# A quantized AdaLN feed-forward kernel on one core: hidden tiles kept in SBUF, gate weights turned by TensorE, and the bias of y added to x by GpSimd

**Profile.** How to read it: one execution, slowest core, us unless ns; L and a number is a source line. 1 busy time by engine, 2 the same in 40 slices (tenths; PEclk the granted TensorE clock), 3 DMA queues, 4 the chain that set the end, 5 groups by cost and what they waited for, 6 DMA issues and landing times.

```text
span 1759.4 us, 20008 instructions
## 1 busy us (share of the span) xinstructions
PE 1677.4 (95%) x7488; PEld 755.8 (43%) x7488; DVE 1145.8 (65%) x1065; ACT 708.0 (40%) x482; POOL 42.3 (2%) x25
## 2 busy tenths in 40 slices
PE   7899679999999999999999999999599999999999
PEld 3343334444444444444444444444244444444444
DVE  5887858565566555598888888888545445445543
ACT  3465501222122122387778787777212112112110
POOL 0000000000000000000000000000000000000000
PEclk9899889999999999999999999999799999999999
DMA  9999726634654554387777777777737546455652
GB/s 340 316 373 374 252 96 221 216 135 165 204 168 172 173 197 158 135 280 258 244 256 255 257 242 259 254 259 260 286 122 290 205 168 268 191 224 205 235 209 104
DMA packets 101776, 397.00 MB, mean 226 GB/s; under 512 B 11058, under 2 KB 20066, under 8 KB 72562
## 3 DMA queue, kind: packets, MB, share of 16 engines
q1 hardware_dynamic: 93250, 379.85, 61.5%
q10 hardware_dynamic: 8496, 16.78, 2.6%
HBM read 238.69 MB, written 157.90 MB: 225 GB/s over the span
## 4 chain that ended last, share of the span: by engine, by line
PE 81%; DMA 6%; DVE 5%; issue 3%; SPq 2%; ACT 1%; POOL 0%; POOLq 0%; ACTq 0%; DVEq 0%
PE psum L1174 19%; PE psum L1176 19%; PE psum L1175 19%; PE psum L1226 7%; PE psum L1228 6%; PE psum L1227 6%; DMA arena<-up_scr 4%; PE psum L1126 2%; PE psum L1113 2%; DVE arena L1048 1%; DVE hq_mem L1060 1%; DMA arena<-s_scr 1%; DMA w_hi<-down_w 1%; SPq L279 1%; ACT arena L640 1%
## 5 line engine op out<-in xcount | busy, mean ns | idle before, releaser
L1174 PE MATMUL psum<-arena,w_hi 128*128 128x512 f16 x1536 | 582.8, 379 | 17.2 <-POOL w_lo L466 17.2
L1175 PE MATMUL psum<-arena,w_hi 128*128 128x512 f16 x1536 | 582.7, 379 | 0.0
L1176 PE MATMUL psum<-arena,w_lo 128*128 128x512 f16 x1536 | 582.7, 379 | 0.0
L555 ACT ACTIVATE arena<-psum 128x2048 f32<-128x2048 f32 x95 | 178.1, 1875 | 413.4 <-PE psum L1176 413.4
L1226 PE MATMUL psum<-w_hi,hq_mem 128*128 128x512 f16 x752 | 285.1, 379 | 3.6 <-DVE hq_mem L1053 3.6
L1227 PE MATMUL psum<-w_lo,hq_mem 128*128 128x512 f16 x752 | 285.0, 379 | 0.0
L1228 PE MATMUL psum<-w_hi,hq_mem 128*128 128x512 f16 x752 | 285.0, 379 | 0.0
L640 ACT ACTIVATE arena<-arena,K 128x2048 int16<-128x2048 f32 x48 | 96.1, 2002 | 392.8 <-DMA arena<-up_scr 386.6
L858 DVE TENSOR_REDUCE gmax<-arena 128x2048 f32 (+1 forms) x48 | 109.7, 2286 | 199.0 <-ACT arena L555 199.0
L1174 PEld LDWEIGHTS psum<-arena,w_hi 128*128 128x128 f16 x1536 | 150.4, 98 | 198.9 <-POOL w_lo L466 17.5
L1176 PEld LDWEIGHTS psum<-arena,w_lo 128*128 128x128 f16 x1536 | 150.4, 98 | 181.7 <-issue 0.8
(11 more groups left out here) (146 smaller groups left out, 1208.6 us busy)
## 6 DMA issues: line engine op xcount, KB each, us to landing
gate_scr<-arena SPq DMA_DIRECT2D x48, 1024.0 KB, 4.6
arena<-gate_scr SPq DMA_DIRECT2D x48, 1024.0 KB, 7.6
arena<-up_scr SPq DMA_DIRECT2D x48, 1024.0 KB, 7.7
up_scr<-arena SPq DMA_DIRECT2D x47, 1024.0 KB, 4.8
hq_mem<-x_in SPq DMA_DIRECT2D x32, 1024.0 KB, 9.3
arena<-g_scr SPq DMA_DIRECT2D x48, 512.0 KB, 5.3
hq_mem<-xT_in SPq DMA_DIRECT2D x16, 1024.0 KB, 10.4
out<-hq_mem ACTq DMA_DIRECT2D x15, 1024.0 KB, 5.2
```

The lines of the kernel that those rows point to most:

```text
L555: nc.scalar.activation(raw[m % 2], half1[m % 2], ACT.Copy).then_inc(done[m % 2], 1)
L1174: T.matmul(half[m % 2][:, o, :], hi, ah, start=(kt == 0), stop=False)
L1175: T.matmul(half[m % 2][:, o, :], hi, al, start=False, stop=False)
L1176: last = T.matmul(half[m % 2][:, o, :], lo, ah, start=False, stop=(kt == HK - 1))
```

**Timings so far.**

- time, median of 3 runs: 1759.12 us (1758.51 to 1763.64)
- profiled execution: 1761.33 us, span 1759.4 us
- TensorE (PE) busy: 1677.4 us (95%)
- VectorE (DVE) busy: 1145.8 us (65%)
- ScalarE (ACT) busy: 708.0 us (40%)
- GpSimd (POOL) busy: 42.3 us (2%)
- TensorE wait before the first gate product: 17.2 us, ended by GpSimd (L466)
- first gate product starts: 232.46 us
- moved by DMA: 397.00 MB, mean 226 GB/s

**Task.**

```python
def _L0_cond_ref(hidden, profile_ids, down_w, down_b, up_w, up_b, ln_g, ln_b):
    ...
    z = jax.nn.relu(jnp.einsum('bsh,bhk->bsk', hidden, Wd) + bd)
    y = hidden + jnp.einsum('bsk,bkh->bsh', z, Wu) + bu
    mu = jnp.mean(y, axis=-1, keepdims=True)
    var = jnp.mean(jnp.square(y - mu), axis=-1, keepdims=True)
    return (y - mu) * jax.lax.rsqrt(var + EPS) * g + b

def _L0_ffn_ref(x, w_gate, w_up, w_down):
    ...
    x = act_qdq(x)
    up = act_qdq(x @ lpbq_dequant(w_up).T)
    gate = act_qdq(x @ lpbq_dequant(w_gate).T)
    sig = fixed_qdq_u16(jax.nn.sigmoid(gate))
    gate = act_qdq(gate * sig)
    o = act_qdq(gate * up)
    return o @ lpbq_dequant(w_down).T
```

**Modification.**

- h is written in place into 16 tiles of SBUF, one for each batch, into which the transposed x is loaded first. The store to HBM and the reload in the gate stage are gone, and the rounding to integers of batches 2 to 15 is done in the first five chunks of the gate stage.
- The gate weights are quantized in their natural order, in three parts. TensorE transposes their high and low f16 parts (96 transposes of 128x128) into PSUM during batches 6 to 8, and ScalarE copies them out in 12 pieces. Up and down weights keep their slices, which are made from the second pair of gate batches on.
- The bias of y is no longer split in three and multiplied with ones. Its row is loaded, broadcast to 128 partitions, and GpSimd adds it to x in four operations a batch. VectorE's add waits for these too.
- x has three buffers in place of four. The loops of the condition stage are written out, and the last stage takes its batches from 0 up.

```diff
-    h_scr = nc.dram_tensor("h_scr", (B - 2, P, TILE), F32).ap()
-    s_scr = nc.dram_tensor("s_scr", (3, P, NS), F32).ap()
-    r_scr = nc.dram_tensor("r_scr", (3, P, NS), F32).ap()
+    s_scr = nc.dram_tensor("s_scr", (2, P, NS), F32).ap()
+    r_scr = nc.dram_tensor("r_scr", (2, P, NS), F32).ap()
     gate_scr = nc.dram_tensor("gate_scr", (NCH, P, CH), F32).ap()
     up_scr = nc.dram_tensor("up_scr", (NCH, P, CH), F32).ap()
-    b_scr = nc.dram_tensor("b_scr", (upb.shape[0], PARTS, H), BF16).ap()
...
-        w_hi = sb("w_hi", [P, 3 * NSL, SL], F16)
-        w_lo = sb("w_lo", [P, 3 * NSL, SL], F16)
-        hq_mem = sb("hq_mem", [P, B * TILE // 2], F32)
-        arena = sb("arena", [P, 15872], F32)
+        hmem = sb("hmem", [P, (4096 + B * TILE * 4) // 4], F32)
+        wg_hi = sb("wg_hi", [P, NSL, SL], F16)
+        wg_lo = sb("wg_lo", [P, NSL, SL], F16)
+        arena = sb("arena", [P, 12352], F32)
         ident = sb("ident", [P, P], F32)
-        ones = sb("ones", [PARTS, P], BF16)
+        ident16 = sb("ident16", [P, P], F16)
...
+        xin = [mem3(arena, p * 8192, ST, H) for p in R3]
+        wdn = [mem3(arena, 24576 + p * 2048, HK, KB) for p in R3]
+        wup = [carve(arena, 30720 + p * 2048, H, F32) for p in R3]
+        bup = [carve(arena, 36864 + p * 2048, H, F32) for p in R3]
...
+            def load_x_in(b):
+                sp.dma_start(xin[b % 3], x[b].rearrange("(t p) h -> p t h", p=P)).then_inc(in_x[b % 3], 16)
+                row = upb[bass.ds(profile(b), 1)].partition_broadcast(P).rearrange("r a n -> r (a n)")
+                sp.dma_start(bup[b % 3], row).then_inc(in_b[b % 3], 16)
...
+            load_xT(0)
             sp.wait_ge(ids_in, 16)
-            load_wd(0, 0)
-            load_col(0, 0)
-            load_z(1, 1)
-            sp.wait_ge(bias_ok, 1)
-            sp.dma_start(b_scr, bias_part[:, :, :]).then_inc(bias_out, 16)
-            load_x_in(0, 0)
-            load_y(0, 0, True)
-            load_z(2, 2)
-            load_col(1, 1)
-            load_y(1, 1)
-            load_x_in(1, 1)
-            load_col(2, 2)
-            load_z(3, 3)
-            load_x_in(2, 2)
-            load_y(2, 2)
+            load_wd(0)
+            load_col(0)
+            load_xT(1)
+            load_wd(1)
+            load_x_in(0)
+            load_y(0)
+            load_xT(2)
+            load_wd(2)
+            load_col(1)
+            load_y(1)
+            load_x_in(1)
+            load_col(2)
+            load_xT(3)
+            load_x_in(2)
+            load_y(2)
             load_blocks(0, 0)
-            load_y(3, 3)
-            load_col(3, 3)
-            load_x_in(3, 3)
-            sp.wait_ge(z_act, 1)
-            load_z(4, 0)
-            sp.wait_ge(y_done, 4)
-            load_y(4, 0)
-            step(0, 0)
-            step(1, 1)
-            spill_scales(0, [0], 32)
-            step(2, 2)
-            load_slice(0)
-            with sp.Fori(0, 2) as i:
-                step(4 * i + 3, 3)
-                step(4 * i + 4, 0)
-                step(4 * i + 5, 1)
-                step(4 * i + 6, 2)
-                sp.wait_ge(prep_lo, i + 1)
-                load_slice(i + 1)
-            step(11, 3, yz_left=False)
-            load_slice(NSL - 1, prep_g, prep_g_in)
-            step(12, 0, x_left=False, yz_left=False)
-            step(13, 1, x_left=False, yz_left=False)
+            load_col(3)
+            sp.wait_ge(z_done, 1)
+            load_wd(3)
+            for b in range(B):
+                if b + 3 < B:
+                    sp.wait_ge(y_done, 4 * b + 4)
+                    load_y(b + 3)
+                if b + 4 < B:
+                    if b + 4 == 10:
+                        sp.wait_ge(prep_w, NG)
+                    if b + 4 in (11, 12):
+                        sp.wait_ge(part_tr, 4 * (b - 5))
+                    if b + 4 == 13:
+                        sp.wait_ge(prep_lo, NG)
+                    load_xT(b + 4)
+                    load_wd(b + 4)
+                if b + 3 < B:
+                    sp.wait_ge(tr_done, 4 * b + 4)
+                    load_x_in(b + 3)
+                if b + 4 < B:
+                    sp.wait_ge(h_evac, 4 * b + 4)
+                    load_col(b + 4)
             sp.wait_ge(y_done, 4 * B)
...
+            for m in range(6):
+                gate_chunk(0, m)
+                if m == 4:
+                    sp.wait_ge(hq_ok, 11)
+                    load_blocks(1, 1)
+            for m in range(6):
+                gate_chunk(1, m)
+                if m == 0:
+                    load_blocks(1, 2)
+                if m == 3:
+                    spill_scales()
+                    sp.wait_ge(hq_ok, B)
+                    load_slice(0)
...
+            def part_lower(p):
+                pool.wait_ge(prep_hi, p + 1)
+                wait(pool, part_tr, 4 * (p - 1))
+                nc.gpsimd.tensor_tensor(part_lo[p % 2], nat[0][p], part_hi[p % 2], ALU.subtract).then_inc(prep_lo, 1)
...
+            def add_bias(b):
+                r = b % 3
+                pool.wait_ge(in_x[r], 16 * (b // 3) + 16)
+                pool.wait_ge(in_b[r], 16 * (b // 3) + 16)
+                for t in range(ST):
+                    nc.gpsimd.tensor_tensor(xin[r][:, t, :], xin[r][:, t, :], bup[r], ALU.add).then_inc(bias_ok, 1)
+            for b in range(B):
+                add_bias(b)
+                if b == 3:
+                    all_max(smax_ok, 1, k("smax0"), k("sall0"), sall_ok)
+                if b + 1 in part_at:
+                    part_lower(part_at[b + 1])
             all_max(hm_ok, 1, k("hm"), k("hma"), hma_ok)
...
+            def part_upper(p):
+                act.wait_ge(prep_w, p + 1)
+                wait(act, part_tr, 4 * (p - 1))
+                nc.scalar.activation(part_hi[p % 2], nat[0][p], ACT.Copy).then_inc(prep_hi, 1)
+            def evac_part(p):
+                for n in range(4):
+                    dst = (wg_hi, wg_lo)[n // 2][:, 2 * (n % 2):2 * (n % 2) + 2, p * GP:(p + 1) * GP]
+                    act.wait_ge(part_tr, 4 * p + n + 1)
+                    nc.scalar.activation(dst, ptr16[n], ACT.Copy).then_inc(part_evac, 1)
...
+            for b in range(1, B - 1):
+                relu(b + 1)
+                if b in part_at:
+                    evac_part(part_at[b])
+                evac_h(b - 1)
+                std(b)
+                norm(b)
+                if b + 2 in part_at:
+                    part_upper(part_at[b + 2])
...
+            def part_quant(p):
+                def blocks(v):
+                    return v.rearrange("p (b e) -> p b e", e=BLK)
+                def scale(v):
+                    return v[:, p * 64:(p + 1) * 64].unsqueeze(2).to_broadcast([P, 64, BLK])
+                wait(dve, prep_w, p)
+                V.tensor_tensor(blocks(part_q), blocks(nat[0][p]), scale(nat_r[0]), ALU.mult).then_inc(prep_q, 1)
+                dve.wait_ge(prep_q, p + 1)
+                V.tensor_tensor(blocks(nat[0][p]), blocks(part_q), scale(nat_c[0]), ALU.mult).then_inc(prep_w, 1)
...
                 def add(t):
+                    dve.wait_ge(bias_ok, 4 * b + t + 1)
                     dve.wait_ge(y_done, 4 * b + t + 1)
                     V.tensor_tensor(xin[r][:, t, :], psum[:, py[t % 2], :], xin[r][:, t, :], ALU.add).then_inc(y_added, 1)
...
-            def quant_h(j, src=hin):
-                if src is hin:
-                    dve.wait_ge(hin_in, 16 * j - 16)
-                V.tensor_scalar(hq[:, bass.ds(j * TILE, TILE)], src, k("rh"), None, ALU.mult).then_inc(hq_ok, 1)
+            def quant_h(j):
+                if j > 0:
+                    dve.wait_ge(hq_ok, (j - 1) // 2 + 1)
+                V.tensor_scalar(hq[:, j * TILE:(j + 1) * TILE], hT[j].rearrange("p k n -> p (k n)"),
+                                k("rh"), None, ALU.mult).then_inc(hq_ok, 1)
...
-            def y_mm(i, o):
-                b, s, r = 4 * i + o, o % 2, o % 4
-                pe.wait_ge(in_y[r], 32 * (i + o // 4) + 32)
+            def y_mm(b):
+                s, r = b % 2, b % 3
+                pe.wait_ge(in_y[r], 16 * (b // 3) + 16)
                 pe.wait_ge(z_act, b + 1)
                 for t in range(ST):
-                    if not (isinstance(b, int) and 4 * b + t < 2):
-                        pe.wait_ge(y_added, 4 * b + t - 1)
-                    T.matmul(psum[:, py[t % 2], :], ones[:, :], bup[r], start=True, stop=False)
+                    wait(pe, y_added, 4 * b + t - 1)
                     T.matmul(psum[:, py[t % 2], :], zsb[s][:, t * P:(t + 1) * P], wup[r],
-                             start=False, stop=True).then_inc(y_done, 1)
-            def transposes(i, o):
-                b, r = 4 * i + o, o % 4
+                             start=True, stop=True).then_inc(y_done, 1)
...
+            def part_transposes(p):
+                pe.wait_ge(prep_lo, p + 1)
+                for n in range(4):
+                    src = (part_hi, part_lo)[n // 2][p % 2]
+                    for a in range(2):
```

(137 more changed lines are left out.)

365 lines of the change are left out of this document (133 added, 232 removed).

**Outcome.** Change in run time: +0.4%.

The changed kernel takes 1769.27 us (median of 12 runs, 1765.91 to 1771.38), against 1760.96 us (median of 12 runs) of the kernel before in the same comparison: ratio 1.004, 95% interval 1.003 to 1.0051. It is slower by 0.4%. Its profiled execution took 1768.29 us, with a span of 1766.5 us. The first gate product starts at 238.95 us in place of 232.46 us, 6.5 us of the 7.1 us by which the spans differ.

The account below looks back on a forecast made before the run. TensorE was taken to set the pace of the condition stage, the only part to change with the step out of it. Gains of 8 + 7 = 15 us, less about 1 us, gave 1745 us, range 1733 to 1758.

Parts of the forecast that it names:

- Its frame: Whole kernel: TensorE does the same products from the first gate product on, so only the condition stage and step out change.
- 9 of 17 us: Condition stage: at most 1.3 us in each of 13 steady batches, 17 us, of which the forecast took 8 us.
- forecast to cost 1 us: Ahead of the first batch: GpSimd's bias add costs about 1 us, a third of the 3.08 us operation.
- Without its two waits a batch is 9.4 us of VectorE's work: Steady condition batches, 10.68 us: without VectorE's idle 0.62 and 0.68 us for products, 9.4 us of its work remain.
- 8 of 17 us are left: Condition stage: 8 us gained of 17, since weight parts tie TensorE, ScalarE and VectorE together in batches 6 to 8.
- The price of the transposes: Condition stage: the 96 new transposes cost TensorE 12 us at most, by the price of the f32 ones.
- 7 us come back at the step into the gate stage: Step into gate stage: TensorE's wait for GpSimd's low weight part, from 225.35 to 232.41 us, goes, giving back 7 us.
- A load wait or two is spared: Loads: fewer stores and broadcasts should spare a load wait or two; no size given, left out of the sum.
- The strongest way to slower: Condition stage: x's three-buffer load loop with GpSimd's adds costs 2 us in 13 batches, 26 us, giving 1770 us; slower 0.09.

**Why the prediction was wrong.**

The forecast was 1745 us and faster; measured were 1769.27 us and slower by 0.4%. Its frame held: what lies behind the first gate product changed by 0.6 us in all (1527.55 in place of 1526.94 us), and the matter lies in the condition stage, where that product moved from 232.46 to 238.95 us.

**The main cause has two parts.** The new way of making the gate weights crowds their work into five batches, which grew by 26.5 us, where the forecast took off 9 of 17 us for it. And GpSimd's bias adds, forecast to cost 1 us, hold VectorE back and cost 19.0 us, more than the bias products that they replace. In sum the first gate product comes 6.5 us later: the new gate weights cost 6.8 us more there than the old ones, the adds 3.9 us more than the bias products, and what is left of the change, h in SBUF among it, then gives 4.2 us back. The 4.2 us are only what is left over (6.8 + 3.9 - 6.5), and they stand if the costs add up, which was not tried. The differences of 6.8, 3.9 and 4.2 us come from single executions and are not firm; by the medians the adds cost 6.5 us more than the bias products. The full costs, 30.4, 23.6, 19.0 and 15.1 us, are clear of the spread.

- **Gate weights.** With their making left out altogether the first gate product starts at 208.50 us in the new kernel and at 208.82 us in the old one. So they cost 30.4 and 23.6 us. The old slices cost almost nothing inside batches 3 to 8 (57.6 us with them, 56.0 without), where two of their eight VectorE operations fell. They were paid for afterwards: 10.4 us from batch 15 to the gate stage, where TensorE waited 17.2 us for the last slice's low part (7.1 us at that place without slices), and 11.8 us in batches 8 to 15, where the chain of work of the kernel before holds two long waits for loads:

```profile
131.35 15.21 DMA w_hi<-down_w
...
183.87 15.97 DMA arena<-s_scr
```

The new parts cost 84.1 - 53.6 = 30.5 us in batches 3 to 8. VectorE's work on them is about the same as before, 6.9 + 7.8 = 14.7 us against 7.0 + 7.0 = 14.0 us. But it comes as two operations in each of three batches in a row, 4.9 us a batch, where a slice had put one of 1.75 us in a batch and VectorE had only 1.3 us a batch to spare. These three batches took 16.6 us longer than before and the two behind them 10.0 us. There ScalarE's copies lie on the chain of work: TensorE's transposes of y waited for the copies of the weights out of PSUM, 6.2 us in all, one wait 5.6 us long. How the 30.5 us fall to VectorE, ScalarE, GpSimd's low parts and TensorE's clock was not tried; all of it was left out at once.
- **The bias.** With the bias product put back and all else as changed, the kernel took 1763.86 us, no different from before (ratio 0.9994 to 1.0017), with the first gate product at 235.07 us; without any bias it took 1749.12 us, with that product at 219.93 us. The bias product thus cost 15.1 us and the adds cost 19.0 us. Of these, 12.5 us are lost even when GpSimd does as many, somewhat shorter operations on data that nobody uses (the first gate product started at 232.44 in place of 219.93 us): they are VectorE being held, not waiting for a result. Set against each other the adds and the bias products differ by stretch. Against the kernel with the bias product they cost 7.5 us in batches 3 to 8 and won 4.0 us in batches 8 to 15.

Point by point:

- *Without its two waits a batch is 9.4 us of VectorE's work.* Right: with the bias left out a steady batch took 9.2 to 9.3 us, against 10.7 us before. With the adds it was 9.9 us (69.1 / 7). The forecast priced the adds as 1 us ahead of the first batch and took them to be free beside VectorE. That step failed. Three small operations went from 0.16 us each to means of 0.67, 0.44 and 0.71 us, which alone is 8.1 + 4.5 + 8.8 = 21.4 us more of VectorE's time over 16 batches.
- *VectorE quantizes as many gate elements as before, and the parts tie the engines together in batches 6 to 8, so 8 of 17 us are left.* This is the step that failed most. The amount was right, and the place was not asked after: quantizing falls in batches 3 to 5, the transposes in 6 to 8, and the five batches from 3 to 8 took 26.5 us more than before, not a few less. The price of the transposes was no trouble: forecast at 12 us at most, they kept TensorE busy for 5.8 us. The clock took a share instead. The granted clock of TensorE, whose two levels are 1.2 and 2.4 GHz, had a mean of 0.82 of the upper one there, in place of 0.96. TensorE stood still for 7.37 us, and the four y products behind that took 3.78 us, where four took 1.88 us at the upper level:

```profile
75.33 1.88 PE L1115 MATMUL psum<-arena 128*128 128x512 f32 x4
...
84.57 3.78 PE L1115 MATMUL psum<-arena 128*128 128x512 f32 x4 [7.37 <-DVE arena L751]
```

The same 3.78 us came at 99.46 and 116.84 us, behind waits of 4.17 and 3.75 us. As an estimate from these rows the clock accounts for 3 x 1.9 = 5.7 of the 26.5 us.
- *7 us come back at the step into the gate stage.* Right in mechanism: TensorE started right behind the activations. The whole way from batch 15 to the first gate product fell by 9.9 us.
- *A load wait or two is spared, left out of the sum.* This term was put at nothing and was worth much: batches 8 to 15 took 85.1 us before and 69.1 us after. Of the 16.0 us, 11.8 went in the old kernel too when the slices were not made (73.3 us).
- *The strongest way to slower, three buffers of x with GpSimd's adds behind them, 1770 us.* The time came out at that, but not for that reason. In the new kernel no wait of VectorE was ended by an add, and in the old kernel, with its four buffers, the adds alone, with the bias row broadcast for them, made it slower by 0.49% (0.32 to 0.65). That the forecast named 1770 us was luck. The time up to batch 3 did grow by 6.0 us, and stayed grown in every variant of the new kernel (64.1 to 66.7 us against 60.0); what in the new order of loads does that was not tried.

**What to carry to other kernels.**

An idle engine is not a free one: before work is moved to GpSimd, count the VectorE operations with two SBUF tiles that run at the same time, since here each could be held by a whole GpSimd operation however small it was itself. When work is moved within a stage, compare its size with the slack of each single step, not of the stage: 4.9 us in each of three batches with 1.3 us of slack cost far more than one operation of 1.75 us in a batch now and then. A sum of gains that are each real can still end below zero when the stage passes from one engine's pace to another's.

**What the runs showed of the hardware.**

A VectorE operation with two tiles of SBUF as inputs that met a running GpSimd operation was held until that was over. The longest case is behind GpSimd's low part of a weight (VectorE and GpSimd of the kernel after):

```profile
134.88 3.08 DVE L767 TENSOR_TENSOR arena<-arena 128x4 f32<-128x4 f32 x1
```

```profile
133.89 4.06 POOL L452 TENSOR_TENSOR hmem<-hmem 128x2048 f16<-128x2048 f32 x1 [8.39 <-ACT hmem L491]
```

The operation on four elements took 3.08 us in place of 0.17 us and ended as GpSimd's did (137.96 and 137.95 us). It goes the other way too: GpSimd's four adds, 4.95 us as a rule, took 8.44 us while VectorE ran its two quantizing operations.

```profile
78.36 2.28 DVE L732 TENSOR_TENSOR hmem<-hmem 128x2048 int16<-128x2048 f32 x1
...
79.06 8.44 POOL L465 TENSOR_TENSOR arena<-arena 128x512 f32<-128x512 f32 x4 [4.17 <-DMA arena<-up_b]
80.68 3.24 DVE L734 TENSOR_TENSOR hmem<-hmem 128x2048 f32<-128x2048 int16 x1
```

VectorE's adds with one input in PSUM stayed at 672 to 693 ns in all 64 cases, and bn_stats at a mean of 682 ns. Two SBUF inputs are not the only case: a tensor_scalar of 128x4, with one tile as input and a median of 0.162 us, took 1.24 us beside the adds that ran from 137.91 us on.

```profile
139.20 1.24 DVE L772 TENSOR_SCALAR arena<-arena 128x4 f32<-128x4 f32 x1
```

The Trainium skill, "SBUF — State Buffer", section "Who interferes with whom", says that a VectorE instruction with two SBUF inputs contends with a GpSimd instruction that reads SBUF and that one of the two is then blocked for the whole of the other; the rows of the operations with two SBUF inputs agree with it.
